# Degrees in groups of strips, and the layer norm of x measured inside the first chunk of a Laplacian product

## The edit

A new class `Head` holds what both stages share: the buffers of the first pieces and x tiles, and two layer norms used in turn. The first stage no longer reads all of x: it reads the strips, and behind them x tiles 0 to 3 and the first three pieces. The column sums are made by a 128x128 matrix of ones against up to 512 columns at a time, and their diagonal is taken by VectorE; degrees are finished in groups of four strips. Only x tiles 0 and 1 are measured and normalised there. In chunk 0 of the second stage, step gp measures x tile gp+2 (VectorE), scales it (GpSimd) and normalises it (ScalarE); GpSimd copies the high part of the features, which ScalarE wrote before, and VectorE takes the low part by one subtraction.

```diff
+class Head:
+    R, XR, AHEAD = 3, 4, 2
+    def __init__(self, prog, io, keep, ctx, x_tiles):
+        self.io, self.keep, self.x_tiles = io, keep, x_tiles
+        self.raw = prog.sb(ctx, "l0_raw", [P, self.R, 2, CW])
+        self.ut = prog.sb(ctx, "l0_ut", [P, B, CW])
+        self.y = prog.sb(ctx, "l0_y", [P, CH, W])
+        self.raw_in, self.xs_in = prog.sems("l0_raw_in", self.R), prog.sems("l0_xs_in", self.XR)
+        self.ln = [LayerNorm(prog, ctx, f"l0_ln_first{k}", B) for k in range(2)]
+        self.lined = prog.sems("l0_lined")
+    def x(self, s):
+        k = s % self.XR * 2
+        return self.ut[:, k:k + 2].rearrange("p a (b f) -> p (a b) f", f=D)
+    def line(self, s):
+        return self.y[:, s % CH].rearrange("p (b f) -> p b f", f=D)
+    def load_piece(self, sp, gp):
+        for k, name in enumerate(("rows", "pieces")):
+            sp.dma_start(self.raw[:, gp % self.R, k], self.io[name][gp // T, gp % T])\
+              .then_inc(self.raw_in[gp % self.R], 16)
+    def load_x(self, sp, s):
+        sp.dma_start(self.x(s), self.x_tiles[s]).then_inc(self.xs_in[s % self.XR], 16)
+    def statistics(self, dve, s):
+        dve.wait_ge(self.xs_in[s % self.XR], 16 * (s // self.XR + 1))
+        self.ln[s % 2].vector(dve, s // 2, self.x(s), s >= 2)
+    def scale(self, pool, s):
+        self.ln[s % 2].pool(pool, s // 2, self.lined[s % 2], s >= 2,
+                            self.keep["dinv"][:, s:s + 1].to_broadcast([P, B]))
+    def features(self, act, s):
+        self.ln[s % 2].scalar(act, s // 2, self.x(s), self.line(s), self.lined[s % 2])
...
+    GROUPS = 4
+    GT = T // GROUPS
+    X_BEHIND, MEASURE_BEHIND = {4: 0, 6: 1}, {8: 0, 10: 1}
...
         @block.sync
         def _(sp):
...
+            for t in range(T):
+                sp.dma_start(up[:, cut(t)], up_d[:, cut(t)]).then_inc(a_in[t], 16)
+                sp.dma_start(lo[:, cut(t)], lo_d[:, cut(t)]).then_inc(a_in[t], 16)
+                if t == 0:
+                    sp.dma_start(acol[:, :], a_col).then_inc(wa_in, 16)
+                    sp.dma_start(wct[:, :], wc_t).then_inc(wa_in, 16)
+                if t in X_BEHIND:
+                    head.load_x(sp, X_BEHIND[t])
+            for k in range(Head.R):
+                head.load_piece(sp, k)
+            for k in range(Head.AHEAD, Head.XR):
+                head.load_x(sp, k)
...
-            pool.tensor_tensor(keep["dinv"][:, :], small[:, 1], keep["halves"][:, :], ALU.pow).then_inc(powered, 1)
+                at = slice(g * GT, (g + 1) * GT)
+                pool.wait_ge(degreed, g + 1)
+                pool.tensor_tensor(keep["dinv"][:, at], small[:, 1, at], keep["halves"][:, at], ALU.pow)\
+                    .then_inc(powered, 1)
+                if g in (1, 2):
+                    pool.wait_ge(powered, g)
+                    head.scale(pool, g - 1)
...
+            for k in range(Head.AHEAD):
+                head.features(act, k)
...
+            def strip(t):
+                dve.wait_ge(a_in[t], 32)
+                dve.tensor_tensor(diag[:, t], up[:, UPPER[t]:UPPER[t] + P], ident[:, :],
+                                  ALU.mult).then_inc(dia_own, 1)
+                dve.wait_ge(dia_own, t + 1)
+                dve.tensor_tensor(up[:, cut(t)], up[:, cut(t)], lo[:, cut(t)], ALU.add).then_inc(added, 1)
+            def degree(g):
+                at = slice(g * GT, (g + 1) * GT)
+                step = Chain(dve, own, 5)
+                step.step(g)
+                first = 1 if g == 0 else 0
+                dve.wait_ge(columned, g * GT + GT - 1)
+                step.link(dve.tensor_tensor(cross[:, first:GT],
+                                            pc[:, g, first * P:].rearrange("p (t j) -> p t j", j=P),
+                                            ident[:, :].unsqueeze(1).to_broadcast([P, GT - first, P]), ALU.mult))
+                step.link(dve.tensor_reduce(csum[:, g * GT + first:(g + 1) * GT], cross[:, first:GT], AX.X, ALU.add))
+                dve.wait_ge(relued, g * GT + GT)
+                step.link(dve.tensor_tensor(total[:, at], sym[:, at], csum[:, at], ALU.add))
+                step.link(dve.tensor_scalar(flag[:, at], total[:, at], 0.0, None, ALU.is_equal))
+                step.link(dve.scalar_tensor_tensor(safe[:, at], total[:, at], 0.5, flag[:, at], ALU.mult, ALU.add))
+                dve.tensor_scalar(keep["ndeg2"][:, at], safe[:, at], -2.0, None, ALU.mult).then_inc(degreed, 1)
+            dve.memset(csum[:, 0:1], 0.0).then_inc(crossed, 1)
+            dve.wait_ge(set_up, 5)
+            for t in range(T):
+                strip(t)
...
+                if t in MEASURE_BEHIND:
+                    head.statistics(dve, MEASURE_BEHIND[t])
+                if t % GT == 1 and t > GT:
+                    degree(t // GT - 1)
+            dve.wait_ge(dia_own, T)
+            dve.tensor_reduce(keep["dia"][:, :], diag[:, :, :], AX.X, ALU.add)
+            dve.wait_ge(crossed, 1)
+            degree(GROUPS - 1)
...
+            pe.wait_ge(set_up, 3)
             for t in range(T - 1):
                 pe.wait_ge(relued, t + 1)
-                for u in range(t + 1, T):
-                    at = UPPER[t] + (u - t) * P
-                    last = pe.matmul(pc[:, u:u + 1], lo[:, at:at + P], ones[:, 0:1], start=(t == 0 and u == 1),
-                                     stop=(t == u - 1), skip_group_check=True)
-            last.then_inc(columned, 1)
+                for k in range((t + 1) // CH, CH):
+                    at = max((t + 1) * P, k * CW)
+                    src = UPPER[t] + at - t * P
+                    last = pe.matmul(pc[:, k, at - k * CW:CW], wide_ones[:, :], lo[:, src:src + (k + 1) * CW - at],
+                                     start=(t == 0), stop=(t == k * CH + CH - 2), skip_group_check=True)
+                last.then_inc(columned, 1)
...
+                s = gp + Head.XR - 2
+                if gp >= 2 and s < T:
+                    sp.wait_ge(head.lined[s % 2], (s - Head.XR) // 2 + 1)
+                    head.load_x(sp, s)
+                if gp >= R:
+                    piece(gp)
...
             def features(s):
-                act.wait_ge(x_in[s % 2], 16 * (s // 2 + 1))
-                for b in range(B):
-                    last = act.activation(g_hi[:, s, b * D:(b + 1) * D], xt[:, s % 2, b * D:(b + 1) * D], ACT.Relu,
-                                          bias=keep["gshift"][:, s, b:b + 1], scale=keep["gscale"][:, s, b:b + 1])
-                last.then_inc(g_high, 1)
+                if s >= CH:
+                    act.wait_ge(g_low, s - CH + 1)
+                head.features(act, s)
...
             total(0)
             for gp in range(PIECES):
-                if gp < T:
-                    features(gp)
                 high(gp)
                 if gp == 0:
                     total(1)
+                if gp + Head.AHEAD < T:
+                    features(gp + Head.AHEAD)
                 total(gp + 2)
...
+            def high_part(s):
+                pool.wait_ge(head.lined[s % 2], s // 2 + 1)
+                pool.tensor_copy(g_hi[:, s], y[:, s % CH]).then_inc(g_high, 1)
+            for s in range(T):
+                high_part(s)
+                if s + Head.AHEAD < T:
+                    head.scale(pool, s + Head.AHEAD)
             prog.clear(pool)
...
             def features(s):
-                dve.wait_ge(x_in[s % 2], 16 * (s // 2 + 1))
-                if s >= 4:
-                    dve.wait_ge(g_low, s - 3)
-                for b in range(B):
-                    last = dve.tensor_scalar(y[:, s % CH, b * D:(b + 1) * D], xt[:, s % 2, b * D:(b + 1) * D],
-                                             keep["gscale"][:, s, b:b + 1], keep["gshift"][:, s, b:b + 1],
-                                             ALU.mult, ALU.add)
-                last.then_inc(g_line, 1)
-                dve.wait_ge(g_line, s + 1)
                 dve.wait_ge(g_high, s + 1)
-                dve.scalar_tensor_tensor(g_lo[:, s], y[:, s % CH], 0.0, g_hi[:, s].bitcast(F32), ALU.max,
-                                         ALU.subtract).then_inc(g_low, 1)
+                dve.tensor_tensor(g_lo[:, s], y[:, s % CH], g_hi[:, s].bitcast(F32), ALU.subtract).then_inc(g_low, 1)
...
             add(0)
             for gp in range(PIECES):
-                if gp < T:
-                    features(gp)
                 if gp:
                     add(gp + 1)
                 low(gp)
+                if gp < T:
+                    features(gp)
                 if gp == 0:
                     add(1)
+                if gp + Head.AHEAD < T:
+                    head.statistics(dve, gp + Head.AHEAD)
                 if gp >= T and gp % T == FINISH:
                     finish(gp // T - 1)
```

More of the change, by code:

```diff
@@ L99, in early, with held @@
         return [self.nc.alloc_semaphore(f"{name}{k}") for k in range(n)]
+    def held(self):
+        sems, self.live = self.live, []
+        return sems
     def adopt(self, sems):
@@ L200, with degrees @@
```

(119 more changed lines are left out.)

## The program it belongs to

```python
h = jnp.maximum(_layernorm(x, axis=-1), 0.0)      # x: 8 x 2048 x 128
x = x + _L0_gnn_ref(h, L0_gnn_W, adj)             # the layer touched here
...                                               # three more graph layers
# _L0_gnn_ref(H, W, A):
HW = jnp.einsum('bnf,fo->bno', H, W)
A_norm = jax.nn.relu((A + A.T) * 0.5)             # A: 2048 x 2048
D = jnp.sum(A_norm, axis=1)
D_safe = jnp.where(D > 0, D, 1.0)
d_inv_sqrt = jnp.where(D > 0, D_safe ** (-0.5), 0.0)
DAD = d_inv_sqrt[:, None] * A_norm * d_inv_sqrt[None, :]
L_norm = jnp.eye(N, dtype=H.dtype) - DAD
out = jnp.einsum('nm,bmo->bno', L_norm, HW)
return jax.nn.relu(out)
```

## The kernel as it stood

| What | us |
|---|---|
| median of 3 runs (2805.61 to 2818.81) | 2812.82 |
| the profiled execution: its time, its span | 2810.04, 2808.2 |
| TensorE busy; VectorE; ScalarE; GpSimd | 2612.4; 2070.2; 1535.2; 459.3 |
| 8 statistics of 128 elements, VectorE (L299), of one tile of x | 1.63 |
| 8 feature tiles of 128x128 on ScalarE (L488), of one tile of x | 3.20 |
| 8 line tiles on VectorE (L603), of one tile of x | 2.13 |
| low part of one feature tile, 128x1024, VectorE (L609) | 1.22 |
| two totals of a piece, ScalarE (L472), the pair with its sums read | 1.33 |
| mask and sum of a piece, VectorE (L576, L577) | 0.42, 0.69 |
| high part of a piece on ScalarE (L482), low part on VectorE (L595) | 0.62, 0.69 |
| clamp and diagonal of a piece, 4 steps of chunk 0 (L582, L584) | 0.43, 0.35 |
| 8 aggregates and two small operations of a layer norm, VectorE (L163, L167, L168) | 0.91 |

### Profiler output for the unedited kernel

One profiled execution on the slowest core, in us unless ns is written; L12 is line 12 of the kernel. 1 busy time (PEld: TensorE's weight loads), 2 busy tenths in 40 slices (PEclk: granted clock), 3 DMA queues, 4 the chain that ended last, 5 costly groups with the idle time before them and its releaser, 6 DMA issues. The chain is left out here.

```text
span 2808.2 us, 38649 instructions
## 1 busy us (share of the span) xinstructions
PE 2612.4 (93%) x13989; PEld 2210.5 (79%) x13989; DVE 2070.2 (74%) x3537; ACT 1535.2 (55%) x2473; POOL 459.3 (16%) x260
## 2 busy tenths in 40 slices
PE   7689999799999998999999998998989898999988
PEld 7578887799999996888887876777868687878744
DVE  8767666567777756776756866878797877787877
ACT  2674554646666555343444344767776675444456
POOL 2100011100011003233301421001101102213420
PEclk9999999799999999999999999999999999999999
DMA  9545444412222327986677774101112217877626
GB/s 375 169 153 183 168 156 141 161 46 76 76 76 91 91 74 244 321 277 232 227 264 264 261 257 154 48 33 51 53 44 55 80 30 224 312 265 246 216 105 255
DMA packets 306973, 460.20 MB, mean 164 GB/s; under 512 B 18496, under 2 KB 143456, under 8 KB 303584
## 3 DMA queue, kind: packets, MB, share of 16 engines
q1 hardware_dynamic: 303328, 445.23, 47.1%
q10 hardware_dynamic: 3456, 12.58, 1.1%
HBM read 369.51 MB, written 88.23 MB: 163 GB/s over the span
## 5 line engine op out<-in xcount | busy, mean ns | idle before, releaser
L1248 PE MATMUL l_acc<-l_a_hi,l_g_hi 128*128 128x512 f32 x1344 | 526.9, 392 | 15.4 <-DVE l_g_lo L1162 15.4
L1248 PE MATMUL l_acc<-l_a_lo,l_g_hi 128*128 128x512 f32 x1344 | 524.3, 390 | 0.0
L1248 PE MATMUL l_acc<-l_a_hi,l_g_lo 128*128 128x512 f32 x1344 | 524.1, 390 | 0.0
L1689 PE MATMUL n_acc<-n_hb,n_p 128*128 128x129 f32 x4096 | 472.5, 276 | 24.8 <-DVE n_p L1615 19.6
L1689 PEld LDWEIGHTS n_acc<-n_hb,n_p 128*128 128x128 f32 x4096 | 464.5, 192 | 28.9 <-issue 15.2
L1081 ACT ACTIVATE l_a_hi<-ring_a 128x1024 fp32r<-128x1024 f32 x168 | 178.1, 1060 | 475.6 <-PE l_acc L1248 453.1
L1615 DVE SCALAR_TENSOR_TENSOR n_p<-ring_a,n_cols,c_mT 128x2048 f32<-128x2048 f32 x128 | 296.9, 2346 | 92.1 <-ACT ring_a L1578 73.7
L1044 POOL TENSOR_TENSOR ring_h<-ring_h 128x512 f32<-128x512 f32 x120 | 230.7, 1927 | 762.7 <-DMA ring_h<-h 344.9
L1159 DVE TENSOR_TENSOR l_a_lo<-ring_a,l_a_hi 128x1024 fp32r<-128x1024 f32 x168 | 229.0, 1363 | 159.7 <-ACT l_a_hi L1081 159.5
L2319 ACT ACTIVATE r_gate<-r_ps,r_bias 128x512 f32<-128x512 f32 (+2 forms) x504 | 296.2, 642 | 79.8 <-PE r_ps L2491 57.0
L1248 PEld LDWEIGHTS l_acc<-l_a_hi,l_g_hi 128*128 128x128 f32 x1344 | 253.2, 188 | 70.2 <-issue 12.1
(11 more groups left out here) (266 smaller groups left out, 4334.4 us busy)
## 6 DMA issues: line engine op xcount, KB each, us to landing
ring_a<-in_adjT_dram SPq DMA_DIRECT2D x288, 512.0 KB, 4.4
ring_h<-h SPq DMA_DIRECT2D x192, 256.0 KB, 4.9
ring_h<-h2b SPq DMA_DIRECT2D x96, 256.0 KB, 4.7
l_raw<-in_rows_dram SPq DMA_DIRECT2D x64, 256.0 KB, 3.0
l_raw<-in_adjT_dram SPq DMA_DIRECT2D x64, 256.0 KB, 3.8
x_ends<-x SPq DMA_DIRECT2D x16, 1024.0 KB, 8.9
x<-x_ends SPq DMA_DIRECT2D x16, 1024.0 KB, 7.2
l_xt<-in_x_dram SPq DMA_DIRECT2D x30, 512.0 KB, 3.5
```

The costliest lines, as they stand in the source:

```text
L1248: last = pe.matmul(acc[:, i], lhs[:, g % RING, b * D:(b + 1) * D], rhs[:, g % RING, cc * CW:(cc + 1) * CW], start=(j == 0 and lhs is g_hi ...
L1689: last = pe.matmul(acc[:, k, o:o + D + 1], pr[:, j % DEPTH, t * P:(t + 1) * P], hb[:, b.par, j], start=(j == 0 and o == 0), stop=(j == T - 1),
```

## Measured

Slower: a run takes 2.4% more time than it did.

The changed kernel takes 2879.98 us (median of 4 runs, 2877.62 to 2885.88) against 2812.47 us (4 runs, 2805.61 to 2818.81): a ratio of 1.024, 95% interval 1.0228 to 1.0252, or 67.5 us more.

A forecast was written before the change was run, and what follows sets the result against it. The prediction took the first stage as bound by loads and chunk 0 by a closed chain of waits across VectorE, GpSimd and ScalarE; 2813 + 76 = 2889 us, stated as 2888, range 2866 to 2906.

The forecast's parts named there:

- main cause: Chunk 0: VectorE, GpSimd and ScalarE wait on each other in a closed chain, 13.2 us a step, so TensorE starves.
- The length of a step: Chunk 0: statistics, the GpSimd way, features, totals, mask and sum, low parts and hand-overs add to 13.2 us.
- the way from VectorE's last small operation over GpSimd to ScalarE: Chunk 0, each step: 2.8 us, and about 0.35 for the added multiplication by dinv.
- the 0.2 us allowed for hand-overs: Chunk 0, each step: some 0.2 us for passing work between engines, part of the 13.2 us.
- The fourteen rounds: Chunk 0: tiles 2 to 15 each take one step of 13.2 us, 185 us in all.
- the diagonal: Chunk 0: 1.6 us more for the diagonal steps, on top of the 185 us.
- TensorE's last two steps: End of chunk 0: 11 us of TensorE work, with the chunk's last matmul near 266 us.
- The start of chunk 0: Second stage begins at about 59 us, TensorE starts chunk 0 near 66 instead of 92.8: 27 us gained.
- the first stage is bound by its loads: First stage: DMA engines full at 408 GB/s, so 7.3 MB less ahead of the last strip saves some 18 us.
- The way to the other side: Chunk 0: without waits for the new tile, steps stay near 6 us, about 2788 us; faster by over 0.5%: 0.05.

## Review

### Why the prediction was right

It said 2888 us (2866 to 2906), slower by 76 us; measured are 2880, slower by 67.5. Its main cause is the one that the runs show; the size of a step was off by 1 us and the start of the chunk by 4 us, and two smaller terms were off as well.

**The main cause.** In chunk 0 the changed kernel orders its work so that one step's work on VectorE, GpSimd and ScalarE is a single chain, with no link of it beside the next step's: statistics of tile gp+2 are VectorE's last work of step gp, ScalarE makes the features of that tile ahead of the totals of piece gp+2, and VectorE's next step begins with the mask and sum that wait for these totals. The prediction read this from the three programs. The trace shows it with 12.16 us a step, where it was 6.0 before the change, and with 64.1 us in which TensorE waits inside the chunk for the low part of the features. The proof is the order alone: with the features made one step later on ScalarE and all work unchanged, the step fell to 7.15 us and the kernel to 2813.05 us, 66.9 us less, as much as the whole loss of 67.5. With only the totals put ahead of the features a step took 10.63 us and the kernel 2857.25 us, for one link of the chain less.

**The length of a step** was mis-sized: 13.2 us predicted, 12.16 measured. The largest part is the way from VectorE's last small operation over GpSimd to ScalarE. It was put at 2.8 us and 0.35 for the extra multiplication, from a place in chunk 1 where GpSimd began 0.5 us late and its power, which began beside a VectorE sum of two inputs (206.27 to 206.95), took 1.91 us; here it took 2.43 us in all (161.01 to 163.44, the power 1.64, the multiplication 0.20). The rest is overlap of some 0.1 us between neighbouring instructions, and the 0.2 us allowed for hand-overs, which the other terms held already. The fourteen rounds, two longer ones at the front among them, took 173.6 us where 185 and 1.6 for the diagonal were allowed: 13 us too long. TensorE's last two steps were put at 11 us and took 13.8. The chunk ended at 257.5 where 266 was predicted; the terms as written (66, 185, 1.6, 11) add up to 263.6, so 2.4 us of the 266 belong to no term. The forecast came so close in part because errors of both signs met, which is luck.

**The start of chunk 0** was predicted at 66 us and came at 70.05. The step that failed here is "the first stage is bound by its loads". That held until about 40 us, where VectorE last waited for a strip (0.87 us). From there VectorE was behind: 20.8 us of its next 24.2 were busy, and the last strip, landed at 49.6 us, was summed only at 57.1, after the degree groups and the statistics of two tiles that the change puts between the strips. Before the change it was much the same: VectorE last waited for a strip at 53.35 us, and in the stretch from 40 to 60 us, whose full DMA engines the prediction read, VectorE was busy 18.26 of 20 us. So the last sum moved from 73.9 to 57.1 us, 16.8 us, and not by the 18 that the loads allow. The larger part of the miss lies behind it: the reduction of the diagonals (2.28 us) and the last degree group still follow the last sum, its power ended at 62.8, and the second stage's first work stood at 64.23, not at 59. From the last strip's sum to the first matmul it is 13.0 us, where it was 18.9: 5.9 us gained instead of the 9 allowed. The gain ahead of the chunk is so 22.8 us instead of 27.

**The clock** was not foreseen: the granted TensorE clock in chunk 0 fell from 1.00 to 0.78. It cost little, because TensorE was not what the steps waited for: with a third of chunk 0's matmuls left out (256 in place of 384) the chunk was 1.9 us shorter and the kernel took 2875.87 us. Only behind the last wait does TensorE's pace count: the last 48 matmuls took 13.8 us, and at the full clock's spacing of 0.227 us they would take 10.9, so the clock cost an estimated 2.9 us.

**The way to the other side**, 2788 us if the steps stayed near 6 us, was not met, and opening the chain gave 2813, not 2788. With the features made a step later a step took 7.15 us; with GpSimd's copy of a tile put ahead of the next tile's scale as well, it took 7.65 us and the kernel 2816.96 us. Both rounds are closed by another queue that works in order, GpSimd's. With the first of the two orders chunk 0 starts 22.9 us earlier than before the change and takes 19.1 us more (116.0 against 96.9), so the start is nearly used up in the chunk, and the time equals that before (ratio 0.9993, interval 0.9983 to 1.0002). That the start's gain can be kept whole was argued, and no run shows it.

### What to carry to other kernels

When work moves into a loop that several engines share, write down for one step what each engine's program does in order and what each piece waits for, and follow it round: if the way comes back to the same engine's same place one step later, the step lasts the sum of its links, whatever the busy shares are. Preparing data two steps ahead helps only if every engine on the way is also behind by a step; here ScalarE asked for the scale in the same step in which VectorE measured it. A low busy share on every engine, with each idle note pointing at the next engine, is how such a round looks in a profile.

### What the hardware showed unexpectedly

TensorE ran part of every step at half clock. Timeline of the changed kernel, TensorE alone, behind a wait of 4.83 us:

```profile
158.55 0.79 PE L735 MATMUL l_acc<-l_a_hi,l_g_hi 128*128 128x512 f32 x1 [4.83 <-DVE l_g_lo L655]
...
162.98 0.63 PE L735 MATMUL l_acc<-l_a_lo,l_g_hi 128*128 128x512 f32 x1
...
163.41 0.63 PE L735 MATMUL l_acc<-l_a_hi,l_g_lo 128*128 128x512 f32 x1
...
164.75 0.40 PE L735 MATMUL l_acc<-l_a_hi,l_g_hi 128*128 128x512 f32 x1
...
164.99 0.39 PE L735 MATMUL l_acc<-l_a_lo,l_g_hi 128*128 128x512 f32 x1
...
170.71 0.50 PE L735 MATMUL l_acc<-l_a_hi,l_g_hi 128*128 128x512 f32 x1 [3.73 <-DVE l_g_lo L655]
```

From 159.14 the matmuls start 0.43 us apart, from about 164.5 only 0.23 us. Behind the next wait, of 3.73 us, the first two starts are 0.34 us apart, and from 171.40 it is 0.43 again: the two levels are 1.2 and 2.4 GHz. The Trainium skill, page "TensorE: Matmul & The Clock Gate", section "What's actually happening", says that a gate passes half the pulses after the array was idle and all of them once it has been busy. The trace agrees. In the kernel with the features one step later, TensorE's waits inside the chunk were 1.4 us a step (20 us in all), and the clock stayed at 0.98.

A GpSimd multiplication of 128x8 took 0.20 us in the changed kernel and 1.31 us where it met VectorE's 128x1024 subtraction (129.68 to 130.99 beside 129.71 to 130.93, in the kernel with the copy ahead of the scale; its mean there was 1.15 us over 14). It ended when the subtraction did. Beside a VectorE reduction, which has one input (57.28 to 59.56, changed kernel), the same multiplication took 0.20 us. The Trainium skill, page "GPSIMD Engine Reference", section "Specifications", says that GpSimd's interfaces to SBUF are shared with VectorE, with contention when VectorE's instruction has two SBUF inputs; the subtraction has two, and the trace agrees. Not every GpSimd operation beside such an instruction is slower: the power ahead of it (127.96 to 129.60) kept its 1.64 us, though VectorE's sum of two inputs ran from 128.50 to 129.19. What decides it, no run here shows.

A power on GpSimd took time by its elements in a row: 1.01 us for 128x4, 1.64 for 128x8, 2.90 for 128x16, 5.43 for 128x32, which is 0.16 us for each and some 0.4 besides. The 128x8 one took up to 2.54 us elsewhere (at 487.64 in the kernel before, where it began beside a 128x1024 addition of VectorE). With degrees in groups of four, the last power before the second stage fell from 2.90 to 1.01 us.
